# Macaron kernel on one core: the first feed-forward stage computes two gathered experts per token instead of all sixteen

## The chip, the cores and the metric

The kernel runs on one core of a Trainium2 chip. The metric is the device time of one execution in microseconds (us). TensorE (PE) multiplies matrices, VectorE (DVE), ScalarE (ACT) and GpSimd (POOL) work on rows, SyncE (SP) issues transfers; each executes its own instructions in order and waits on semaphores that others raise.

## The reference

The input is 8 sequences of 256 tokens with 128 channels, 2048 rows in all. Six stages follow each other: F0, AT, F0, F1, LA, F1 (the two halves of a macaron block, twice). F0 is the stage that the change rewrites; both uses of it have the same weights:

```
n = layernorm(x)
logits = n @ router_w.T                        # 16 experts
top_vals, top_idx = top_k(logits, 2)           # two experts for each token
w_full[token, top_idx] = sigmoid(top_vals)     # all other weights are zero
gate, up = split(n @ gate_up_w[e])             # for every expert e: 128 -> 2*128
moe = sum over e of w_full[:, e] * ((silu(gate) * up) @ down_w[e])
shared = (silu(n @ sg.T) * (n @ su.T)) @ sd.T  # inner width 256, for every token
x = x + 0.5 * (moe + shared)
```

AT is causal attention, F1 a feed-forward stage in which each expert chooses its tokens, LA a layer that interpolates rows at learned positions.

## The kernel before

All 2048 rows stay in SBUF (`x`). A chunk is 512 rows (four tiles of 128 tokens), and there are four chunks. F0 holds the 16 experts and the two halves of the shared layer as 18 units of weights, split into a high and a low f16 part (`guh`, `gul`, `wd16`), so that each product of f32 quality is three f16 matmuls (`matmul3`, L293). For each chunk and each unit (4 x 18 = 72 units in a use):

- `up` on PE (L447): three matmuls of 512 columns for the gate, three for the up part;
- `silu` on ACT (L565), then on DVE the product (L673), and for an expert the product with its gate row (L678), which `f0_sync` brings from DRAM spread over 128 partitions (L841); a gate row is zero for tokens that didn't choose the expert;
- `high_part` on ACT (L572) and `low_part` on POOL (L801) split the hidden rows into two f16 parts;
- `down` on PE, three units later (`LAG`): three matmuls of 512 columns (L472 to L475) that accumulate all 18 units of a chunk in one PSUM bank.

The chunk's result is copied, transposed back (L496) and added to `x` (L685). Normalisation (`begin0`, `finish0`, `scale_and_shift`, `normalise0`, `rows0`, `high0`, `low0`), routing (`logits`, `top_two`, `gates`) and the normalisation for the following stage are written by hand into the loop of an earlier chunk. `PREPS` numbers these preparations. In the first use the raw weights are also scaled and split beside chunk 0 (L598, L599, L719, L724, L806). SP issues every transfer.

In LA, `position` multiplies two small matrices per sample, and `result` (L1769) sums two halves with two matmuls.

Of the kernel before, what the change touches and what calls it, by code (L numbers as in the profile page):

```python
# [6 lines left out]
F32 = mybir.dt.float32  # L7
# [42 lines left out]
POSK = 2 * PIECES  # L50
PR, GR, DR = 3, 3, 4
# [27 lines left out]
def columns(i):  # L79
# [9 lines left out]
PREPS = ((0, 0), (0, 1), (0, 2), (1, 0), (0, 3), (1, 1), (1, 2), (1, 3),  # L89
         (2, 0), (2, 1), (2, 2), (3, 0), (2, 3), (3, 1), (3, 2), (3, 3))  # L90


def prep_no(stage, c):

    return PREPS.index((stage, c)) if (stage, c) in PREPS else stage * NC + c


def macaron_kernel(nc, a, out):

    ctx = ExitStack()  # L100
    with ctx:
# [23 lines left out]
        guh = sb("guh", [P, U0, 2 * HID], F16)  # L125
        gul = sb("gul", [P, U0, 2 * HID], F16)
        wd16 = sb("wd16", [P, 2, U0, C], F16)
# [20 lines left out]
        sg, su, hT = work[:, 0:2, :], work[:, 2:4, :], work[:, 4:6, :]  # L148

        rt = sb("rt", [P, 6, NT, E0])  # L150
        rs = sb("rs", [P, 6, NT])
# [3 lines left out]
        outT = sb("outT", [P, CHUNK])[:, :]  # L155
        gbuf = sb("gbuf", [P, 2, 2, CHUNK])[:, :, :, :]
        gring = [gbuf[:, 0], gbuf[:, 1], su]
        gts = sb("gts", [E0, CHUNK])
        th = sb("th", [P, TPC * E0])
        logit = sb("logit", [P, TPC, E0])[:, :, :]  # L160
        left = sb("left", [P, TPC, E0])[:, :, :]
        gate = sb("gate", [P, TPC, E0])[:, :, :]
# [13 lines left out]

        rawgu = part(U0 * 2 * HID).rearrange("p (u h) -> p u h", u=U0)
# [10 lines left out]

        cosd = part(TPB * HD).rearrange("p (t c) -> p t c", t=TPB)
# [7 lines left out]
        selS = part(WS * P // 2).bitcast(F16).rearrange("p (s l) -> p s l", s=WS)  # L197
# [7 lines left out]
        def flat(v):  # L205
            return v.rearrange("p a b -> p (a b)")

# [38 lines left out]
        wdnf = wd16[:, :, :, :].rearrange("p a u c -> p (a u c)").bitcast(F32)  # L246
        posT = wdnf[:, 0:NT * P // 2].bitcast(BF16)
        guf = guh[:, :, :].rearrange("p a b -> p (a b)").bitcast(F32)
        dxs = guf[:, 0:4 * CHUNK].rearrange("p (r m b t c) -> p r m b t c", r=2, m=2, b=BPC, t=TPB)
        glf = gul[:, :, :].rearrange("p a b -> p (a b)")  # L250
# [9 lines left out]
        tops = sb("tops", [BATCH // 2 * E1, 3, SEQ])  # L260
# [17 lines left out]
        gdr = nc.dram_tensor("gdr", [2 * NC, E0, CHUNK], F32)  # L278
# [31 lines left out]
        def statistics(dve, i, c):  # L310
            if isinstance(i, int) and i < NC:
                dve.wait_ge(s(f"ld_x{c}"), 16)
            for k, t in enumerate(slots(c)):
                nc.vector.bn_stats(stats[:, t:t + 1, :], x[:, ds(c * TPC + k, 1), :]).then_inc(s("stats"), 1)

        def moments(dve, i, c):
            wait_apart(dve, s("stats"), nth(i, TPC, TPC - 1))
# [4 lines left out]
        def normalise(dve, i, c, dst):  # L322
            dve.wait_ge(s("rstd"), nth(i, 1))
            for k, t in enumerate(slots(c)):
                last = nc.vector.tensor_scalar(dst(k), tile(x, c, k), mv[:, t, 0:1], rstd[:, t:t + 1],
                                               ALU.subtract, ALU.mult)
            last.then_inc(s("xn_ready"), 1)
# [7 lines left out]
        def inverse_deviation(pool, i, c):  # L335
            ts = slice(slots(c)[0], slots(c)[-1] + 1)
            nc.gpsimd.tensor_scalar(rvar[:, ts], mv[:, ts, 1], LN_EPS, None, ALU.add).then_inc(s("rvar"), 1)
            pool.wait_ge(s("rvar"), nth(i, 1))
# [21 lines left out]
        def split_act(act, dst, src, wait, n, name):  # L360
            act.wait_ge(s(wait), n)
            nc.scalar.activation(dst, src, ACT.Copy, scale=WSCALE).then_inc(s("hi_" + name), 1)

        def split_dve(dve, dst, src, hi, name, done):
            dve.wait_ge(s("hi_" + name), 1)
            nc.vector.scalar_tensor_tensor(dst, src, WSCALE, hi, ALU.mult, ALU.subtract).then_inc(s(done), 1)
# [9 lines left out]
        LAG = 3  # L376
        ORDER0 = tuple(range(E0, U0)) + tuple(range(E0))
        SH = U0 - E0

        def jobs0(use, c):  # L380

            return (8, 11, 14, 5) if use and c == NC - 2 else (6, 9, 12, 14)
        PAIRS0 = E0 // 2
        RING0 = 3

        def unit0(q, i):

            return q * U0 + i

        def gated_before(n):  # L390

            return n // U0 * E0 + max(0, n % U0 - SH)

        def wait_up_read(eng, n):

            if n % U0 < SH:
                eng.wait_ge(s("f0_hT"), n + 1)
            else:
                eng.wait_ge(s("f0_su"), gated_before(n) + 1)
# [27 lines left out]
        def begin0(dve, stage_, c):  # L427
            if stage_ == 0:
                dve.wait_ge(s(f"ld_x{c}"), 16)
            for t in slots(c):  # L430
                nc.vector.bn_stats(stats[:, t:t + 1, :], x[:, t:t + 1, :]).then_inc(s("stats"), 1)
# [4 lines left out]
        def scale_and_shift(pool, stage_, c):  # L436
# [5 lines left out]
            pool.wait_ge(s("rstd"), prep_no(stage_, c) + 1)  # L442
            nc.gpsimd.tensor_tensor(nmr[:, ts], nmean[:, ts], rstd[:, ts], ALU.mult).then_inc(s("mr_ready"), 1)  # L443

        def f0_tensor(pe, use, puse):
            def up(c, i):
                n, u, r = unit0(use * NC + c, i), ORDER0[i], unit0(use * NC + c, i) % 2  # L447
                cs = slice(c * CHUNK, (c + 1) * CHUNK)
                if i == 0:
                    pe.wait_ge(s("xT_ready"), XT0 + prep_no(puse, c) + 1)  # L450
                if n < U0 and i % 2 == 0:
                    pe.wait_ge(s("gu_split"), i // 2 + 1)
                if n >= 2:
                    pe.wait_ge(s("f0_sg"), n - 1)
                gs, us = slice(0, HID), slice(HID, 2 * HID)
                matmul3(pe, bank(r), guh[:, u, gs], gul[:, u, gs], xTh[:, cs], xTl[:, cs]).then_inc(s("f0_g"), 1)
                if n >= 2:
                    wait_up_read(pe, n - 2)
                if use and c == 0 and i == 1:
                    pe.wait_ge(s("logit0_out"), use * NC + 1)  # L460
                matmul3(pe, bank(2 + r), guh[:, u, us], gul[:, u, us], xTh[:, cs], xTl[:, cs]).then_inc(s("f0_u"), 1)

            def down(c, i):
                q = use * NC + c
                n, u = unit0(q, i), ORDER0[i]
                o, h = bank(5 + q % 2), unit0(q, i) % LAG
                if i == 0 and q >= 2:
                    pe.wait_ge(s("f0_out"), q - 1)
                if n < U0 and i % 2 == 0:
                    pe.wait_ge(s("dn_split"), i // 2 + 1)  # L470
                pe.wait_ge(s("f0_hh"), n + 1)
                nc.tensor.matmul(o, wd16[:, 1, u, :], hh[:, h, :], start=(i == 0), stop=False, skip_group_check=True)  # L472
                nc.tensor.matmul(o, wd16[:, 0, u, :], hh[:, h, :], start=False, stop=False, skip_group_check=True)  # L473
                pe.wait_ge(s("f0_hl"), n + 1)
                nc.tensor.matmul(o, wd16[:, 0, u, :], hl[:, h, :], start=False, stop=(i == U0 - 1),  # L475
                                 skip_group_check=True).then_inc(s("f0_down"), 1)

            def logits(c, after, b=7):
                pe.wait_ge(s("xT_ready"), XT0 + after)
# [1924 lines left out]
```

## Time and profile before

| | us |
|---|---|
| median of 3 runs (948.35 to 950.99) | 949.73 |
| profiled execution | 954.03 |
| its span, first to last instruction | 950.6 |
| mean granted TensorE clock (1 is 2.4 GHz) | 0.956 |

Busy shares of the span: PE 89%, DVE 72%, ACT 65%, POOL 53%; the DMA engines carried 84.81 MB. A matmul's busy time in the profile is longer than the distance between two matmuls, because they are pipelined; the pace is read from the start times. The first F0 runs from 0 to about 178 us, the second from 374 to about 548 us.

### The profile page before, as it was taken

The numbers are of one execution on the slowest core, as the hardware profiler recorded it, in microseconds if no ns is written. First come the engines' busy times: TensorE is split into PE (matmuls) and PEld (weight loads), VectorE is DVE, ScalarE is ACT, GpSimd is POOL, SyncE is SP. The second block draws the span as 40 slices with busy tenths as digits, with TensorE's granted clock in tenths as the row PEclk, the third lists the DMA queues.
The fourth block names the chain that finished last, engine by engine and source line by source line (L and its number), as shares of the span: only waits on it lengthen the run. The fifth ranks groups of instructions, "written<-read, shape, count | busy, mean of one in ns | idle before, by whom it ended". The sixth has DMA issues, their size and how long they took to land.

```text
span 950.6 us, 16975 instructions
## 1 busy us (share of the span) xinstructions
PE 850.4 (89%) x5520; PEld 508.8 (54%) x5520; DVE 680.0 (72%) x1636; ACT 614.0 (65%) x1315; POOL 506.9 (53%) x551
## 2 busy tenths in 40 slices
PE   5899998699999998899999687779999999997877
PEld 2344444367777776444444265645554554554656
DVE  4878666689999985668677867326577775789572
ACT  5776675578878875577676474846666565673645
POOL 4675665687777772575766544604233233343344
PEclk9999999999999999999999987989999998999789
DMA  4854223100000000634232000046686576672001
GB/s 135 292 164 139 106 92 110 44 1 1 2 1 2 1 1 1 202 104 138 84 135 89 22 2 2 1 126 152 180 182 171 132 163 175 151 163 54 1 13 34
DMA packets 34706, 84.81 MB, mean 89 GB/s; under 512 B 4150, under 2 KB 21174, under 8 KB 30518
## 3 DMA queue, kind: packets, MB, share of 16 engines
q1 hardware_dynamic: 34620, 83.74, 31.5%
q8 instruction: 44, 0.72, 0.3%
q14 instruction: 42, 0.34, 0.1%
HBM read 78.10 MB, written 5.64 MB: 88 GB/s over the span
## 4 chain that ended last, share of the span: by engine, by line
PE 53%; DVE 18%; POOL 9%; ACT 9%; issue 8%; DMA 1%; DVEq 0%; POOLq 0%; SPq 0%; ACTq 0%
PE psum L1791 13%; PE psum L295 5%; PE psum L297 5%; PE psum L296 5%; DVE psum L673 4%; POOL rt L801 4%; DVE work L678 4%; PE psum L951 3%; PE psum L1780 3%; PE psum L941 3%; ACT xn L414 2%; POOL rstd L339 2%; PE psum L952 1%; PE psum L963 1%; PE psum L965 1%
## 5 line engine op out<-in xcount | busy, mean ns | idle before, releaser
L801 POOL TENSOR_TENSOR rt<-work,rt 128x512 f16<-128x512 f32 x144 | 167.5, 1166 | 119.9 <-ACT rt L572 119.7
L1791 PE MATMUL psum<-arena,guh 128*128 128x512 f32 (+31 forms) x544 | 171.6, 438 | 5.0 <-DVE arena L2029 4.1
L1937 ACT ACTIVATE arena<-psum,shiftj 128x512 f32<-128x512 f32 (+31 forms) x272 | 118.7, 493 | 85.7 <-PE psum L1780 85.0
L572 ACT ACTIVATE rt<-work 128x512 f16<-128x512 f32 x144 | 90.3, 627 | 64.0 <-DVE work L678 61.2
L1791 PEld LDWEIGHTS psum<-arena,guh 128*128 128x128 f32 x544 | 92.9, 193 | 72.1 <-issue 48.1
L295 PE MATMUL psum<-xTh,gul 128*128 128x512 f16 (+1 forms) x300 | 116.6, 389 | 11.5 <-DVE psum L673 10.0
L296 PE MATMUL psum<-xTl,guh 128*128 128x512 f16 x288 | 111.8, 388 | 0.0
L297 PE MATMUL psum<-xTh,guh 128*128 128x512 f16 x288 | 111.7, 388 | 0.0
L673 DVE TENSOR_TENSOR psum<-work,psum 128x512 f32<-128x512 f32 x128 | 88.7, 693 | 31.7 <-ACT work L565 17.7
L565 ACT ACTIVATE work<-psum 128x512 f32<-128x512 f32 x144 | 84.5, 587 | 31.4 <-PE psum L297 31.0
L2155 POOL TENSOR_TENSOR lent<-lent,work 128x472 f32<-128x472 f32 (+6 forms) x42 | 45.5, 1083 | 95.0 <-DVE arena L2029 94.7
L2029 DVE TENSOR_SCALAR arena<-arena 128x1542 f32<-128x1542 f32 (+16 forms) x68 | 50.6, 744 | 49.9 <-ACT arena L1937 49.3
L1122 POOL TENSOR_TENSOR arena<-work,arena 128x512 f32<-128x512 f32 x64 | 81.3, 1271 | 5.0 <-DVE arena L1069 4.2
L678 DVE TENSOR_TENSOR work<-psum,gbuf 128x512 f32<-128x512 f32 x86 | 59.5, 692 | 19.3 <-DMA gbuf<-gdr 4.4
L2049 DVE TENSOR_TENSOR work<-psum,atw 128x512 f32<-128x512 f32 (+10 forms) x96 | 53.3, 564 | 12.8 <-PE psum L1791 7.4
L475 PE MATMUL psum<-rt,wd 128*128 128x512 f16 x144 | 55.7, 387 | 6.3 <-POOL rt L801 5.9
L414 ACT ACTIVATE xn<-x,nmr,rstd 128x128 f32<-128x128 f32 x96 | 39.4, 482 | 32.1 <-POOL nmr L443 32.1
L473 PE MATMUL psum<-rt,wd 128*128 128x512 f16 x144 | 55.6, 386 | 0.0
L472 PE MATMUL psum<-rt,wd 128*128 128x512 f16 x144 | 55.4, 385 | 0.1
L295 PEld LDWEIGHTS psum<-xTh,gul 128*128 128x128 f16 (+1 forms) x300 | 29.8, 99 | 47.6 <-DVE psum L673 15.3
L1065 DVE TENSOR_TENSOR work<-psum,arena 128x512 f32<-128x512 f32 x64 | 44.0, 688 | 12.1 <-ACT work L1005 11.4
L1620 POOL TENSOR_TENSOR arena<-work,arena 128x512 f16<-128x512 f32 x32 | 37.2, 1178 | 25.0 <-ACT work L1444 24.9
(236 smaller groups left out, 2056.8 us busy)
## 6 DMA issues: line engine op xcount, KB each, us to landing
atw<-wdr SPq DMA_DIRECT2D x32, 1024.0 KB, 8.2
gbuf<-gdr SPq DMA_DIRECT2D x43, 512.0 KB, 3.7
work<-gdr SPq DMA_DIRECT2D x21, 512.0 KB, 3.8
wdr<-work SPq DMA_DIRECT2D x32, 128.0 KB
arena<-in_L_ffn_gate_up_w SPq DMA_DIRECT2D x4, 512.0 KB, 6.3
x<-in_L_attn_x SPq DMA_DIRECT2D x4, 256.0 KB, 6.3
arena<-in_L_ffn_down_w SPq DMA_DIRECT2D x4, 256.0 KB, 6.8
atw<-in_L_ffn_w SPq DMA_DIRECT2D x1, 1024.0 KB, 5.3
```

The source lines that it names most:

```text
L295: nc.tensor.matmul(o, ll, rh, start=True, stop=False)
L296: nc.tensor.matmul(o, lh, rl_, start=False, stop=False)
L297: return nc.tensor.matmul(o, lh, rh, start=False, stop=True)
L414: last = nc.scalar.activation(xn[:, t, :], x[:, t, :], ACT.Identity, bias=nmr[:, t:t + 1], scale=rstd[:, t:t + 1])
L565: nc.scalar.activation(sg[:, n % 2, :], bank(n % 2), ACT.Silu, scale=1.0 / WSCALE).then_inc(s("f0_sg"), 1)
L572: nc.scalar.activation(hh[:, n % LAG, :], hT[:, n % 2, :], ACT.Copy).then_inc(s("f0_hh"), 1)
L673: nc.vector.tensor_tensor(bank(4), sg[:, r, :], bank(2 + r), ALU.mult).then_inc(s("f0_su"), 1)
L678: nc.vector.tensor_tensor(hT[:, r, :], bank(4), gring[p % RING0][:, (i - SH) % 2, :], ALU.mult).then_inc(s("f0_hT"), 1)
L801: nc.gpsimd.tensor_tensor(hl[:, n % LAG, :], hT[:, n % 2, :], hh[:, n % LAG, :], ALU.subtract).then_inc(s("f0_hl"), 1)
L1122: nc.gpsimd.tensor_tensor(qr[:, u, :], rpA[:, u % 2, :], rpB[:, u % 2, :], ALU.add).then_inc(s("rot_ready"), 1)
L1791: last = nc.tensor.matmul(pair(bank(4 + n % GR), lo, hi, len(PAIRS[i])), dxs[:, g // BPC % 2, int(right), g % BPC, jt, :], u, start=(m == ...
L1937: last = nc.scalar.activation(u, pair(bank(n % PR), lo, hi, len(PAIRS[i])), ACT.Relu, bias=shiftj[:, col:col + 1], scale=-1.0 if right els ...
```

## The change

In each use of F0 the two shared units still run for all chunks (8 units). The experts run on gathered rows. The tokens are taken in two halves of 1024. For a half, DVE works out from the routing masks where each of the 2048 (token, expert) pairs goes when rows are ordered by expert, each expert's rows beginning at a multiple of 128 (`positions`); this gives 32 tiles of 128 rows, some partly or wholly empty, and a table of 32 expert numbers (`tab`). POOL sends the normalised rows to DRAM with 16 indirect DMAs of 128 rows (`send_rows`). Four tiles make an expert unit, so there are 16 expert units in a use. For each, SP reads four expert numbers from `tab` into registers and loads the four tiles' weights (196,608 bytes each, from a DRAM copy of the split weights), then the 512 gathered rows. PE transposes the rows (`turn`), ACT and DVE split them, and `up` and `down` run tile by tile: 36 matmuls of 128 columns. ACT copies the result, SP stores it to DRAM, and POOL fetches each token's two rows with 16 indirect DMAs for a half (`fetch_rows`); DVE multiplies them by the gates and adds them to `x`. `low_part` moves from POOL to DVE. The preparation of the next stage stands behind the expert units instead of inside the loop. In LA, `position` does its two samples with one matmul, DVE adds the two halves before `result`, POOL clears `posT`, ACT copies the positions twice. The core of the diff, new lines only for new functions:

```diff
+        LAG = 2
+        RH = 3
+        WB = 4
+        SLOTS = 32
+        SU = NC * SH
+        HU = SLOTS // TPC
+        EU = HALVES * HU
...
         def f0_tensor(pe, use, puse):
+            def up(i):
...
+                    e = expert0(use, i - SU)
+                    pe.wait_ge(s("xg_split"), e + 1)
+                    pe.wait_ge(s(f"w_in{e % WB}"), 64 * (e // WB + 1))
+                    parts = tuple((wr[use][e % WB][:, t], slice(t * P, (t + 1) * P), xh2[:, e % 2, t * P:(t + 1) * P],
+                                   xl2[:, e % 2, t * P:(t + 1) * P]) for t in range(TPC))
...
+                    for w, cols, xh, xl in parts:
+                        last = matmul3(pe, bank(2 * k + r)[:, cols], w[:, hi], w[:, lo], xh, xl)
+                    last.then_inc(s(name), 1)
...
+            def unit(i):
+                up(i)
+                if i >= LAG:
+                    down(i - LAG)
...
+            def turn(e):
+                g = expert0(use, e)
+                pe.wait_ge(s(f"xg_in{g % 2}"), 16 * (g // 2 + 1))
+                if g:
+                    pe.wait_ge(s("xg_split"), g)
+                for t in range(TPC):
+                    last = nc.tensor.transpose(bank(4)[:, t * P:(t + 1) * P], xgb[:, g % 2, t * P:(t + 1) * P], ident[:, :])
+                last.then_inc(s("xg_turned"), 1)
...
+            ranks(1)
+            turn(0)
+            for e in range(EU):
+                if e + 1 < EU:
+                    turn(e + 1)
+                unit(SU + e)
...
+            for i in range(UN - LAG, UN):
+                down(i)
+            rows0(pe, puse + 1, 0, done)
+            rows0(pe, puse + 1, 1, ("xT_ready", XT0 + prep_no(puse + 1, 0) + 1))
...
         def f0_scalar(act, use, puse):
...
+            for e in range(EU):
+                if e >= LAG + 1:
+                    copy_result(e - LAG - 1)
+                if e + 1 < EU:
+                    high_rows_of(e + 1)
+                high_part(SU + e - 1)
+                silu(SU + e)
...
         def f0_vector(dve, use, puse):
...
+            gates(2)
+            gates(3)
+            positions(1)
+            low_rows_of(0)
+            for e in range(EU):
+                if e + 1 < EU:
+                    low_rows_of(e + 1)
+                low_part(SU + e - 1)
+                hidden(SU + e)
...
         def f0_gpsimd(pool, use, puse):
+            def send_rows(h):
...
+                for t in range(TH):
+                    for k in range(2):
+                        nc.gpsimd.indirect_dma_start(xgd[h].ap(), bass.IndirectOffsetOnAxis(ap=idx[:, h, t, k:k + 1], axis=0),
+                                                     xn[:, h * TH + t, :], None).then_inc(s(f"x_sent{h}"), 16)
+            def fetch_rows(h, between):
+                for r in range(2):
+                    pool.wait_ge(s(f"y_stored{r}"), 16 * (H + 1) * HU // 2)
+                for t in range(TH):
+                    if t % TPC == 0 and H:
+                        pool.wait_ge(s("f0_added"), (H - 1) * HC + t // TPC + 1)
+                    for k in range(2):
+                        nc.gpsimd.indirect_dma_start(yb[:, t, k, :], None, ygd[h].ap(),
+                                                     bass.IndirectOffsetOnAxis(ap=idx[:, h, t, k:k + 1], axis=0)
+                                                     ).then_inc(s(f"y_back{t // TPC}"), 16)
+                    between(t)
...
         def f0_sync(sp, use, between):
+            def load(e):
+                g, h = expert0(use, e), e // HU
...
+                if g >= WB:
+                    sp.wait_ge(s("f0_down"), unit0((g - WB) // EU, SU + (g - WB) % EU) + 1)
+                for t in range(TPC):
+                    j = e % HU * TPC + t
+                    expert = sp.value_load(tab[0:1, h, j:j + 1], min_val=0, max_val=E0 - 1)
+                    sp.dma_start(wr[use][g % WB][:, t, :],
+                                 whl.ap()[ds(expert, 1)].rearrange("o p w -> (o p) w")).then_inc(s(f"w_in{g % WB}"), 16)
+                if e % HU == 0:
+                    sp.wait_ge(s(f"x_sent{h}"), 2 * TH * 16 * (use + 1))
+                if g >= 2:
+                    sp.wait_ge(s("xg_turned"), g - 1)
+                src = xgd[h].ap()[e % HU * CHUNK:(e % HU + 1) * CHUNK].rearrange("(t p) c -> p t c", p=P)
+                sp.dma_start(xgb[:, g % 2, :].rearrange("p (t c) -> p t c", c=C), src).then_inc(s(f"xg_in{g % 2}"), 16)
+            def store(e):
+                sp.wait_ge(s("y_copied"), g + 1)
...
+            for e in range(EU):
+                load(e)
+                if e >= LAG + 1:
+                    store(e - LAG - 1)
+                between(e)
```

## Rows read from the trace of the kernel before

**Rows 1.** Windows by stage: engines' busy us (instructions), granted clock, DMA share, GB/s.
```profile
0.00:177.84 177.84, 156.09 (x773) 72.87 (x773) 124.56 (x288) 115.74 (x223) 110.33 (x120) 0.99 0.44 141
374.14:548.50 174.36, 158.48 (x783) 72.36 (x784) 127.85 (x294) 110.48 (x208) 105.29 (x106) 0.95 0.32 105
626.00:893.00 267.00, 247.29 (x1148) 138.69 (x1148) 182.18 (x385) 157.55 (x358) 86.54 (x89) 0.96 0.61 147
```
**Rows 2.** Page, chain that ended last: share of the span by engine.
```profile
PE 53%; DVE 18%; POOL 9%; ACT 9%; issue 8%; DMA 1%; DVEq 0%; POOLq 0%; SPq 0%; ACTq 0%
```
**Rows 3.** PE timeline (start, us, operation): one unit, both stage ends.
```profile
151.34 0.38 PE L295 MATMUL psum<-xTh,gul 128*128 128x512 f16 x1
153.28 0.38 PE L295 MATMUL psum<-xTh,gul 128*128 128x512 f16 x1
...
177.84 0.38 PE L295 MATMUL psum<-atw,xTl 128*128 128x512 f16 x1
...
548.50 3.62 PE L1289 MATMUL psum<-arena 128*128 128x512 f16 x8
```
**Rows 4.** PE timeline in F1: 24 matmuls of 128 columns, own weights each.
```profile
600.11 0.22 PE L1354 MATMUL psum<-w,arena 128*128 128x128 f16 x1
...
601.45 0.22 PE L295 MATMUL psum<-lent,w1l 128*128 128x128 f16 x1
```
**Rows 5.** PE timeline at the start of AT, after an idle stretch.
```profile
184.01 1.11 PE L408 MATMUL psum<-ident,xn 128*128 128x128 f32 x4 [1.73 <-ACT xn L414]
184.92 0.63 PE L295 MATMUL psum<-atw,xTl 128*128 128x512 f16 x1
185.35 0.63 PE L296 MATMUL psum<-atw,xTh 128*128 128x512 f16 x1
...
187.03 0.38 PE L297 MATMUL psum<-atw,xTh 128*128 128x512 f16 x1
```
**Rows 6.** Groups by line: operation, count, busy us, mean ns, idle before.
```profile
L425 DVE TENSOR_TENSOR xTl<-psum,xTh 128x512 f16<-128x512 f32 x20 | 13.7, 683 | 13.7 <-ACT xTh L420 13.5
L1214 DVE MAX8 top<-tops 32x8 f32<-32x256 f32 x32 | 13.2, 411 | 0.6
L669 DVE SCALAR_TENSOR_TENSOR work<-work,psum 128x512 f32<-128x512 f32 x16 | 10.9, 679 | 19.7 <-ACT work L565 14.1 <-POOL rt L801 5.6
L806 POOL TENSOR_TENSOR gul<-arena,guh 128x512 f16<-128x512 f32 x9 | 10.8, 1205 | 6.1 <-ACT guh L598 6.1
L724 DVE SCALAR_TENSOR_TENSOR wd<-arena,wd 128x256 f16<-128x256 f32 x9 | 6.0, 668 | 0.3 <-ACT wd L599 0.2
L719 DVE TENSOR_SCALAR arena<-arena 128x512 f32<-128x512 f32 x9 | 4.9, 541 | 3.8 <-DMA arena<-in_L_ffn_down_w 3.4 <-DMA arena<-in_L_ffn_shared_down_w 0.4
L579 ACT ACTIVATE outT<-psum 128x512 f32<-128x512 f32 x8 | 4.7, 588 | 6.5 <-PE psum L475 6.5
```
**Rows 7.** Timeline, opening: routing of a chunk on DVE, normalisation on POOL and ACT.
```profile
6.25 0.23 POOL L440 TENSOR_SCALAR nmean<-mv 128x4 f32<-128x4 f32 x1 [5.36 <-DVE mv L319]
8.32 1.65 ACT L414 ACTIVATE xn<-x,nmr,rstd 128x128 f32<-128x128 f32 x4 [2.68 <-POOL nmr L443]
...
13.25 0.22 DVE L696 COPY logit<-psum 128x64 f32<-128x64 f32 x1 [0.65 <-PE psum L297]
...
14.80 0.20 DVE L705 TENSOR_SCALAR left<-left 128x64 f32<-128x64 f32 x1
```
**Rows 8.** Transfers: issues, KB each, median us from issue to landing.
```profile
out_x<-x SPq DMA_DIRECT2D x4, 256.0 KB, 2.3
gdr<-gts SPq DMA_DIRECT2D x8, 32.0 KB, 1.6
```
**Rows 9.** SP timeline: two issues, one behind the other.
```profile
381.99 0.90 SPq L841 DMA_DIRECT2D gbuf<-gdr  x2
```
**Rows 10.** Window in the opening: the DMA engines full (share, GB/s last).
```profile
22.00:30.00 8.00, 5.54 (x19) 2.02 (x18) 5.15 (x8) 4.18 (x10) 4.91 (x5) 0.79 1.06 322
```
**Rows 11.** Chain of waits in LA: the two-half result of a chunk.
```profile
706.79 1.81 PE psum L1769 x16
```

More of the change, by code:

```diff
@@ L553, in f0_tensor @@
-            for i in range(U0 - LAG, U0):
-                down(NC - 1, i)
-                if use and i == U0 - LAG:
-                    choice_ranks(pe, 0, 7)
-            turn_result(NC - 1, ("rank_ready", 1) if use else ("vo_split", 2))
+                pe.wait_ge(s("small_split"), SMALL["rw"])
+            else:
+                pe.wait_ge(s("at_done"), 1)
+            logits(0, 3 if use else 7)
+            q = use * NC
+            rows0(pe, puse, 1, ("logit0_out", q + 1))
+            logits(1)
@@ new lines, in f0_scalar @@
+            silu(3)
+            high_part(2)
+            high0(act, puse, 3)
+            if use == 0:
+                high_weights(7)
+                high_weights(8)
+            silu(4)
+            high_part(3)
+            gate_tanh(3)
+            for i in range(5, SU):
+                silu(i)
+                high_part(i - 1)
+            high_rows_of(0)
+            for e in range(EU):
[5 more added lines that the diff above has]
+                silu(SU + e)
+                if use == 0 and e in (3, 6):
+                    fold_scalar(act, e // 3 - 1)
+                if e % 2 and e // 2 < NC:
+                    side(e // 2)
@@ L786, in f0_vector @@
-            if use == 0:
-                fold_vector(dve, 1)
-            if use:
+            gates(1)
+            positions(0)
+            if use == 0:
+                low_weights(2)
+            low_part(0)
+            moments0(2)
+            if use == 0:
+                scale_weights(3)
+                scale_weights(4)
+            low_part(1)
+            moments0(3)
+            low0(dve, puse, 2)
+            if use == 0:
+                scale_weights(5)
+                low_weights(3)
+                scale_weights(6)
+                low_weights(4)
@@ new lines, in f0_vector @@
+            hidden(2)
+            route(2)
+            if use == 0:
+                scale_weights(7)
+                low_weights(5)
+                scale_weights(8)
+                low_weights(6)
+            hidden(3)
+            low_part(2)
+            low0(dve, puse, 3)
+            hidden(4)
+            low_part(3)
+            route(3)
+            if use == 0:
+                low_weights(7)
+                low_weights(8)
+            for i in range(5, SU):
+                hidden(i)
+                low_part(i - 1)
+                if i % 2:
+                    add_shared(i // 2 - 2)
@@ new lines, in f0_vector @@
+            gates(2)
[7 more added lines that the diff above has]
+                hidden(SU + e)
+                if e in (0, 2):
+                    add_shared(2 + e // 2)
+                if use == 0 and e in (3, 6):
+                    fold_vector(dve, e // 3 - 1)
+            low_part(UN - 1)
+            for c in range(HC):
+                add_result(c)
+                begin0(dve, puse + 1, c)
+                finish0(dve, puse + 1, c)
@@ L789, in f0_vector @@
+            low0(dve, puse + 1, 0)
+            low0(dve, puse + 1, 1)
+            if use:
+                choice_shift(dve, 0, 7)
+                choice_probs(dve, 0)
+                choice_copy(dve, 0, 7)
+                for k in range(TOPK // 8):
+                    choice_top(dve, k)
+                choice_gates(dve, 0)
                 choice_slots(dve, 0, 7)
+            add_result(2)
+            begin0(dve, puse + 1, 2)
+            finish0(dve, puse + 1, 2)
+            low0(dve, puse + 1, 2, 4 if use else 7)
```

842 lines of the change are left out of this document (439 added, 403 removed).

## The prediction

> **What bounds the kernel now.** I read the stage windows first, then the chain that ended last, then the timeline of PE. The windows [rows 1] show that in both uses of F0 PE is busy for about 156 of 178 us at a granted clock of 0.95 to 0.99, that is at its upper level of 2.4 GHz, with the other engines below that and the DMA engines at 0.32 to 0.44. The chain [rows 2] gives PE 53% of the span. In the timeline a unit begins 1.94 us after the one before it [rows 3]: nine matmuls of 512 columns at 0.215 us, without a gap. So F0 is a stream of 72 units on PE, 72 x 1.94 = 140 us of its 175 us, and whatever makes PE wait is paid in full. The first use ends where AT's first matmul starts, at 177.84, the second where F1's does, at 548.50 [rows 3].
>
> **What the change takes from PE.** A use keeps 8 shared units (15.5 us) and gets 16 expert units for 64. Their matmuls have 128 columns and weights of their own, but that costs no pace: in F1 24 such matmuls take 1.34 us, 0.056 us each [rows 4]. A warm expert unit is 36 x 0.056 = 2.0 us, and four transposes before it about 0.9 us. The PE work saved is 64 x 1.94 - 16 x 2.9 = 78 us a use. The question is whether PE gets its operands at that pace.
>
> **The period of an expert unit.** It does not, by the order of the code. Before unit e, PE executes `turn(e+1)`, which waits for the gathered rows of e+1. SP issues these behind the four weight loads of e+1, and `load(e+1)` begins with a wait for `down(e-3)` (the ring of four weight buffers). PE does `down(e-3)` at the end of unit e-1. So from the third unit on nothing is fetched ahead: unit e-1 ends, SP loads e+1, PE turns e+1, and only then does unit e run. The unit's own operands lie ready all that time. In SP's order there is also `store(e-3)` ahead of `load(e+1)`; it waits for ACT's copy of the unit that just ended. One period is:
>
> - the copy on ACT, 0.59, as L579 [rows 6]; the store's issue, 0.45, half of two issues in 0.90 [rows 9];
> - four times a register load and an issue. The trace has no register load. Its bounds are 0 and the 1.6 us of the shortest transfer from issue to landing [rows 8]; I take the middle, 0.8, as an estimate. 4 x (0.8 + 0.45) = 5.0;
> - the rows' issue, 0.45, and landing: 2.3 for a transfer of the same 256 KB [rows 8], and 0.6 behind the last weight tile (0.197 MB at the 322 GB/s of a full stretch [rows 10]), 2.9;
> - `turn` 1.1 and the 36 matmuls 2.9. PE has then been idle for 9 us. At the start of AT, after idling, four transposes took 1.11 and matmuls came every 0.43 us, half the pace (1.2 GHz), from 184.01 until about 187.03 [rows 5]. So the transposes and 18 matmuls run at 0.107, the rest at 0.056.
>
> The sum is 13.4 us. The Trainium skill (DMA: Bandwidth & Descriptors, Latency and other measured facts) gives a register load from memory a floor of about 0.6 us; by that the period would be 12.6 and the forecast 19 us lower; no row here shows one.
>
> Twelve loads of a use (e = 4 to 15) are gated in this way: 12 x 13.4 = 161 us. The last unit and the last two `down` add 7 us.
>
> **Before the expert units.** First use: DVE carries the routing. Its work up to the end of the second `positions` is 4.6 us to the first rows, nine weight steps of 0.54 + 0.67, four chunks' statistics (1.3 each, an estimate from the six small operations of a chunk), four `low0` at 0.68, four routings of 1.75 (13.25 to 15.00), eight `hidden` at 0.68, seven `low_part` (0.68 as L425, its nearest row, since it now runs on DVE), and two `positions` (22 operations like those of a routing, 6 us each, an estimate) with small ones: 55 us [rows 6, 7]. Waits on the chain POOL, ACT, PE, ACT for a new chunk (2.1 + 1.65 + 1.2 [rows 7]) bring it to about 68. Meanwhile POOL has its nine splits of 1.2 [rows 6] and can send at about 55. An indirect DMA of 128 rows is not in the trace: below, SP's 0.45 for an issue; above, 2.3, if each cost its round trip [rows 8, 9]. I take 1.2, what POOL's own full-width operation L806 costs [rows 6]. 16 x 1.2 + 1.6 gives 76 for the first half; the second half is sent beside the first expert units. Three ungated loads, 5.4 us each, then put the third expert unit at 97. The last `down` ends at 97 + 161 + 7 = 265.
>
> The Trainium skill (the same page and section) puts a GpSimd DMA's first byte at about 1 us, for emission; with 1.0 instead of 1.2 the forecast is 13 us lower; no row here shows it.
>
> Second use: no weights to split. From 374 the same counts give the end of the second `positions` at 421, POOL sends from 399.5 to 418.5, and the third expert unit starts at 441; the last `down` ends at 441 + 168 = 609.
>
> **Behind them.** Before, 1 to 2 us lay between the last `down` and the next stage, because the next stage's normalisation was woven into the loop. Now the last store lands 3.3 us after the end, POOL fetches 16 times 1.2 with two normalisations of 2 us in between (26.6 in all), a third one, ACT's 1.65 and PE's and ACT's turn follow: AT starts at 265 + 31 = 296, 118 us later than before. In the second use F1's first choice of tokens (some 12 us of DVE: sixteen selections of 0.41, L1214 and its like [rows 6], and the softmax) and its one-hot rows stand in the same tail and end it at 48 us: 609 + 48 = 657, 108 us later.
>
> **The rest.** In LA eight of a chunk's 16 result instructions go (1.81 us, on the chain [rows 11]): 4 x 0.9 = 4 us gained. The added halves on DVE (8 times 0.35, half of L425's 0.68 for half its columns [rows 6]) hide beside PE there, as does POOL's clearing (DVE 182 and POOL 87 of 267 us [rows 1]); uncovered, both would cost 5. `position` keeps its columns: nothing. The DMA traffic, 1.3 MB for a unit at 322 GB/s, is 4.1 us [rows 10] and hides in the period.
>
> **The sum.** Against the profiled 954.0: 954 + 118 + 108 - 4 = 1176. That execution lies 4.3 us above the median of the runs, so I expect 1170.
>
> **The rivals.**
>
> 1. *The loads run ahead after all*, so that units come at PE's pace (3.0 us, warm) or the DMA engines' (4.1). This is the other side: 24 gated periods less 13.4 + 3.0 give 1170 - 250 = 920, and it decides at a period of 4.2 us, where the gain on PE just pays for the heads and tails; at 4.1 it is 947. For it: four weight buffers, and SP has little else to do. Against it: the wait stands ahead of the loads, and the rows are issued last. 6%.
> 2. *Register loads cost nearly nothing*: the four weight loads are issued in 1.8 us, their 0.79 MB then hold back the rows by another 0.6, and the period is 10.8: 1170 - 62 = 1108. For it: SP's issues are back to back in the trace. Against: a load must read memory before its DMA can be issued. 22%.
> 3. *POOL becomes the bound*: an indirect DMA costs 2.3. The sends delay both expert loops by 17 and the exposed fetches both tails by 18: +70, 1240. The Trainium skill speaks for this side (SBUF — State Buffer, Who interferes with whom: a DVE operation in a two-port mode, or one with two SBUF inputs against a GpSimd read, blocks GpSimd for its whole length). The trace neither excludes nor prices it for an indirect DMA. 20%.
>
> The forecast itself has 50%, and 2% stay for what I have not seen.
>
> **How the numbers follow.** A period that is wrong by 1 us moves the result by 24 us, an indirect DMA by 1 us moves it by 63. The forecast's own range is a period of 12 to 15.5: 1135 to 1220. Rivals 2 and 3 widen it to 1075 and 1255; below lie rival 1 and a cheap register load together with cheap sends. 0.3%, 3 us, is about what a measurement of this kernel can tell from no change. Only rival 1 comes near or under the old time: faster 0.05, same 0.01, slower 0.94.
>
> **What would show it.** In the changed profile: between two expert units PE idle for 8 to 10 us, released by the DMA of the gathered rows; granted clock well below 0.95 in the expert stretch; SP's loads starting right after ACT's copy; 13 us from one silu to the next; DVE and ACT idle for two thirds of it; after the last `down` some 20 us in which POOL alone issues. A period of 3 to 5 us, or PE waiting for weights rather than rows, would make the prediction wrong; so would a tail without POOL.

## The result, and the profile after

The changed kernel takes 1203.6 us (four runs, 1201.4 to 1205.4) against 949.9 us (four runs): 1.266 times as long, 95% interval 1.262 to 1.269. Its profiled execution took 1201.4 us, span 1199.4. The forecast of 1170 had direction and mechanism; it is 34 us short.

The stage windows, columns as in [rows 1]: first use of F0, its expert stretch alone, second use, the same 267 us of LA.

```profile
0.00:307.11 307.11, 102.26 (x894) 85.67 (x895) 92.68 (x284) 76.07 (x149) 91.95 (x113) 0.66 0.46 135
111.43:264.00 152.57, 50.47 (x448) 47.87 (x448) 22.95 (x35) 29.37 (x52) 18.69 (x19) 0.62 0.37 105
506.25:803.94 297.69, 100.48 (x906) 84.18 (x906) 92.64 (x291) 71.49 (x136) 84.93 (x98) 0.63 0.31 90
880.00:1147.00 267.00, 246.96 (x1060) 134.94 (x1061) 191.09 (x408) 163.78 (x370) 85.70 (x89) 0.97 0.62 147
```

PE is busy for 102 us in the first use instead of 156 [rows 1], and the use takes 307 us instead of 178. Its granted clock fell from 0.99 to 0.66; no engine and no DMA share is near full in the expert stretch. LA looks as before.

The chain that ended last (page), then the stage ends in PE's timeline, which answer to [rows 3]:

```profile
PE 46%; DVE 11%; SPq 10%; issue 9%; DMA 8%; ACT 8%; POOL 8%; POOLq 0%; DVEq 0%; ACTq 0%
```

```profile
307.11 0.63 PE L307 MATMUL psum<-atw,xTl 128*128 128x512 f16 x1
...
803.94 3.57 PE L1500 MATMUL psum<-arena 128*128 128x512 f16 x8 [2.64 <-DVE arena L1730]
```

SP's queue and DMA have come into the chain (10% and 8%; [rows 2] had 0 and 1). The first use ends 129.3 us later than before (307.11 - 177.84). The second begins at 506.25 and takes 297.7 us instead of 174.4, 123.3 more. AT takes 2.8 us more, F1 and LA together 6.6 less.

One period of an expert unit in the timeline, all engines:

```profile
182.14 1.11 PE L556 MATMUL psum<-ident,work 128*128 128x128 f32 x4 [8.65 <-DMA work<-xgd]
183.04 0.31 PE L307 MATMUL psum<-xh,arena 128*128 128x128 f16 x1
183.15 0.31 PE L308 MATMUL psum<-xl,arena 128*128 128x128 f16 x1
...
186.34 0.39 PE L519 MATMUL psum<-lent,rt 128*128 128x128 f16 x4
186.76 0.60 ACT L640 ACTIVATE ysb<-psum 128x512 f32<-128x512 f32 x1 [1.60 <-PE psum L519]
187.38 0.38 SPq L1038 DMA_DIRECT2D ygd<-ysb  x1
188.53 3.68 SPq L1022 DMA_DIRECT2D lent<-whl  x4
192.25 0.43 SPq L1029 DMA_DIRECT2D work<-xgd  x1
...
195.51 1.12 PE L556 MATMUL psum<-ident,work 128*128 128x128 f32 x4 [8.79 <-DMA work<-xgd]
```

Each step waits for the one above it: transposes and matmuls 4.62, copy 0.62, store and first register load 1.15, weights 3.72, rows 3.26, together 13.37 us, and PE is idle for 8.8 of them. Over the 12 periods from the fourth turn of a use to its last the mean is 13.88 in the first use (97.40 to 264.00) and 13.81 in the second. The waits by engine give the sum over both uses (us, times, longest):

```profile
PE psum L556 <- DMA work<-xgd: 268.3, 32, 17.2
```

The head of the second use on POOL, and the tail of the first on PE:

```profile
528.28 0.23 POOL L454 TENSOR_SCALAR nmean<-mv 128x4 f32<-128x4 f32 x1 [18.85 <-DVE mv L333]
...
536.99 1.13 POOL L964 DMA_INDIRECT xgd<-xn,idx  x1 [0.56 <-issue]
538.42 0.96 POOL L964 DMA_INDIRECT xgd<-xn,idx  x1 [0.30 <-issue]
```

```profile
272.75 0.39 PE L519 MATMUL psum<-lent,rt 128*128 128x128 f16 x4
287.23 1.11 PE L420 MATMUL psum<-ident,xn 128*128 128x128 f32 x4 [14.10 <-ACT xn L426]
...
306.20 1.11 PE L420 MATMUL psum<-ident,xn 128*128 128x128 f32 x4 [10.91 <-ACT xn L426]
```

The positions of the first half were there at 523.0 (DVE, L822), but POOL normalises two more chunks before it sends, and DVE takes their statistics only behind the positions. In the tail PE waits for the fetch and the normalisations.

### The profile page after: what moved, and what is told of

Its sections match the earlier page's. It is cut to its first block, busy times and chain, and to the rows that moved or that the text cites. A ratio compares the mean times of both kernels' runs of the same rounds, so it can differ in the third digit from the quotient of the medians.

```text
span 1199.4 us, 17464 instructions
## 1 busy us (share of the span) xinstructions
PE 733.7 (61%) x5604; PEld 526.3 (44%) x5604; DVE 621.8 (52%) x1652; ACT 538.9 (45%) x1175; POOL 468.8 (39%) x537
## 4 chain that ended last, share of the span: by engine, by line
PE 46%; DVE 11%; SPq 10%; issue 9%; DMA 8%; ACT 8%; POOL 8%; POOLq 0%; DVEq 0%; ACTq 0%
PE psum L1997 11%; DMA work<-xgd 8%; SPq L1021 4%; PE psum L307 4%; PE psum L308 4%; PE psum L309 4%; SPq L1022 4%; PE psum L1986 3%; PE psum L1161 3%; POOL xgd L964 3%; PE psum L556 2%; ACT xn L426 2%; PE psum L1151 2%; POOL rstd L346 2%; DVE x L762 1%
## 5 line engine op out<-in xcount | busy, mean ns | idle before, releaser
L556 PE MATMUL psum<-ident,work 128*128 128x128 f32 x128 | 34.2, 419 | 268.3 <-DMA work<-xgd 268.3
L742 DVE TENSOR_TENSOR xl<-psum,xh 128x512 f16<-128x512 f32 x32 | 22.1, 692 | 305.5 <-ACT xh L633 305.5
L1997 PE MATMUL psum<-arena,wall 128*128 128x512 f32 (+31 forms) x544 | 169.9, 435 | 5.4 <-DVE arena L2238 3.8
L556 PEld LDWEIGHTS psum<-ident,work 128*128 128x128 f32 x128 | 22.0, 210 | 274.9 <-DMA work<-xgd 274.9
L976 POOL DMA_INDIRECT yb<-ygd,idx x64 | 61.2, 957 | 188.0 <-DVE x L762 109.7
L1997 PEld LDWEIGHTS psum<-arena,wall 128*128 128x128 f32 x544 | 92.1, 191 | 73.5 <-issue 51.0
L964 POOL DMA_INDIRECT xgd<-xn,idx x64 | 65.1, 1017 | 19.7 <-issue 19.7
L420 PEld LDWEIGHTS psum<-ident,xn 128*128 128x128 f32 x80 | 12.2, 190 | 120.3 <-ACT xn L426 108.8
L2258 DVE TENSOR_TENSOR work<-psum,atw 128x512 f32<-128x512 f32 (+10 forms) x96 | 53.3, 566 | 12.2 <-DMA atw<-wdr 7.1
L437 DVE TENSOR_TENSOR xTl<-psum,xTh 128x512 f16<-128x512 f32 x20 | 13.8, 688 | 73.5 <-ACT xTh L432 73.5
L1275 DVE TENSOR_TENSOR work<-psum,arena 128x512 f32<-128x512 f32 x64 | 44.1, 689 | 12.0 <-ACT work L1215 11.3
L731 DVE SCALAR_TENSOR_TENSOR work<-work,psum 128x512 f32<-128x512 f32 x48 | 32.9, 685 | 29.2 <-ACT work L611 23.4
L1279 DVE TENSOR_TENSOR arena<-psum,arena 128x256 f32<-128x256 f32 x128 | 47.8, 415 | 0.0
L1986 PE MATMUL psum<-wall,arena 38*128 38x512 bf16 (+14 forms) x136 | 46.3, 343 | 1.5 <-ACT arena L2113 1.5
```

What stands on the lines that cost most here:

```text
L556: last = nc.tensor.transpose(bank(4)[:, t * P:(t + 1) * P], xgb[:, g % 2, t * P:(t + 1) * P], ident[:, :])
L964: nc.gpsimd.indirect_dma_start(xgd[h].ap(), bass.IndirectOffsetOnAxis(ap=idx[:, h, t, k:k + 1], axis=0), xn[:, h * TH + t, :], None).then_ ...
L976: nc.gpsimd.indirect_dma_start(yb[:, t, k, :], None, ygd[h].ap(), bass.IndirectOffsetOnAxis(ap=idx[:, h, t, k:k + 1], axis=0)).then_inc(s( ...
L1986: nc.tensor.matmul(pair(bank(n % PR), lo, hi, len(PAIRS[i])), selS[0:POSR + POSK, i, :], posT[:, 0:len(PAIRS[i]), g * SEQ + lo:g * SEQ + h ...
L1997: last = nc.tensor.matmul(pair(bank(4 + n % GR), lo, hi, len(PAIRS[i])), dxs[:, g // BPC % 2, int(right), g % BPC, jt, :], u, start=(m == ...
L2258: nc.vector.tensor_tensor(pair(o, lo, hi, k), pair(bank(4 + n % GR), lo, hi, k), wring[:, block_ % WR, at:at + k, lo:hi], ALU.mult).then_i ...
```

## The experiments

Each starts from the changed kernel (1203.6) and was measured beside the kernel before, whose median stayed at 950.7 to 952.5; differences of 3 us or less between kernels mean little here. e9 has six runs, e10 and e12 have twelve, the others two.

**e1, rows ahead of the weights**, in SP's `load(e)`:

```diff
+                if e:
+                    rows(e)           # wait xg_turned, issue xgd -> xgb
                 if g >= WB:
                     sp.wait_ge(s("f0_down"), ...)
...                                    # four register loads and weight issues
-                (the same issue here)
```

> The rows of a unit are issued ahead of its four weight loads (from the second unit of a use on) instead of behind them; everything else is as in the changed kernel, 1203.6 us. Theory (a serial chain: ACT's copy, the store's issue, four register loads and weight issues, the rows' issue and landing, turn, matmuls): PE waits for the rows, which now start 4.4 us earlier (0.77 + 3.68), while the weights land beside the turn and the unit before. The mean period falls from 13.85 to about 9.4 us, 24 gated loads times 4.4 = 106 us: 1098. Rival A (the period is the time to move 1.3 MB for a unit, whatever the order): the same bytes, no change, 1203. Rival B (the weights are what PE really waits for, the rows only land last by chance): PE's idle time moves from the transposes to the first matmul of a unit, gain under 25 us, 1180 to 1203.

Measured 1087.2. SP and PE in its timeline:

```profile
546.60 0.41 PE L519 MATMUL psum<-lent,rt 128*128 128x128 f16 x4
547.04 0.60 ACT L640 ACTIVATE ysb<-psum 128x512 f32<-128x512 f32 x1 [1.74 <-PE psum L519]
547.66 0.38 SPq L1045 DMA_DIRECT2D ygd<-ysb  x1
548.09 0.51 SPq L1017 DMA_DIRECT2D work<-xgd  x1
549.67 3.64 SPq L1033 DMA_DIRECT2D lent<-whl  x4
551.14 1.11 PE L556 MATMUL psum<-ident,work 128*128 128x128 f32 x4 [4.13 <-DMA work<-xgd]
```

The transposes now start while the weights are still being issued, and the mean period is 9.6 and 9.5, as the theory has it. That is 103 us of the 116; the units ahead of the gated ones gave most of the rest (from the first turn of a use to the fourth 11.9 us instead of 16.4). The bytes are the same, so rival A is out; PE still waits for rows, so B is out.

**e2, the expert numbers read ahead:** SP loads the next unit's four registers before it waits for the store.

```diff
                 load(e, numbers)
+                if e + 1 < EU:
+                    numbers = numbers_of(e + 1)    # four value_load
                 if e >= LAG + 1:
                     store(e - LAG - 1)
```

> SP reads the four expert numbers of the next unit into registers ahead of the wait for the store, so that the four weight issues follow one another without a register load between them. Theory (a register load stops SP for about 0.7 us, and four of them lie in the chain of a unit): 4 x 0.45 = 1.8 us instead of 4.45, less 0.6 by which the rows may now land behind the weights: 2.0 to 2.65 a period, 24 times: 1140 to 1155. Rival (the register load is nearly free and an issue whose address is in a register takes 0.9 to 1.1 us itself): the loads are only moved, the four issues still take 3.6 us, 1190 to 1203.

Measured 1165.8, between the two: 38 us, 1.6 a period (12.2).

```profile
601.54 0.38 SPq L1042 DMA_DIRECT2D ygd<-ysb  x1
602.12 1.95 SPq L1026 DMA_DIRECT2D lent<-whl  x4
604.11 0.44 SPq L1033 DMA_DIRECT2D work<-xgd  x1
...
608.48 1.11 PE L556 MATMUL psum<-ident,work 128*128 128x128 f32 x4 [7.60 <-DMA work<-xgd]
```

From the end of the store's issue to the rows' issue are 2.19 us instead of 4.49 (187.76 to 192.25): a register load is 2.30 / 4 = 0.58 us. The rows, closer behind the weights, land later: in this unit 4.37 us after their issue, on average 4.1 (23 of the gated units; one more took 6.9) instead of 3.5 (24) in the changed kernel. So the 0.6 of the theory for this loss was right, and 2.30 - 0.65 gives the 1.6 of a period. What the theory had too large is the gain from the loads, 2.65 against 2.30.

**e3, PE runs the unit first:**

```diff
+                unit(SU + e)
                 if e + 1 < EU:
                     turn(e + 1)
-                unit(SU + e)
```

> PE executes unit e ahead of the transposes of e+1 instead of behind them. Theory with the store in the chain: unit e no longer waits, but ACT's copy of unit e-2 stands in ACT's order behind the rows' copy of e+1, so SP's store and the next loads start only after turn(e+1): turn 1.1 + three ACT operations 1.65 + copy 0.6 + store 0.4 + 0.77 + 3.68 + 0.43 + landing 2.7 = 11.3 us a period instead of 13.85, 24 times: 1143. Rival (PE's order alone ties the units together; once unit e runs at once, two units share one load's latency, period about 8): 1063. Second rival (the matmuls are hidden already and PE's order doesn't matter): 1203.

Measured 1168.4, periods 12.5 and 12.3. SP's stores, and what ACT does ahead of the first:

```profile
605.68 0.38 SPq L1038 DMA_DIRECT2D ygd<-ysb  x1
617.07 0.38 SPq L1038 DMA_DIRECT2D ygd<-ysb  x1
```

```profile
602.51 0.59 ACT L611 ACTIVATE work<-psum 128x512 f32<-128x512 f32 x1
602.99 0.63 ACT L1070 ACTIVATE w1h<-atw 128x512 f16<-128x512 f32 x1
...
605.06 0.59 ACT L640 ACTIVATE ysb<-psum 128x512 f32<-128x512 f32 x1
```

This pair of stores is 11.4 us apart, as the theory has it (11.3). Behind units 1, 3, 5 and 7 of a use ACT also splits weights of a later stage (in the second use L1070 and L1071, four operations, 2.07 us) ahead of the copy; with PE's order turned nothing covers them. I had left them out. They are a part of the difference: the last six periods of the second use, which have none, average 11.7. That PE's order alone ties the units together (1063) is refuted.

**e4, a fetch issued twice:** in the first use each gather of the first half, in the second each of the second half, the copy into a spare buffer; whatever waits for a fetch waits for both copies.

> Each indirect DMA of the first half's fetch in the first use, and of the second half's fetch in the second use, is issued twice (the second copy goes to a spare buffer). Theory (POOL pays about 1.26 us for an indirect DMA by itself; the first half's fetch lies in POOL's idle time beside the expert units, the second half's in the tail that sets the end): first use +0, second use 16 x 1.26 = +20 us, 1224. Rival A (an indirect DMA costs its round trip or its transfer, so that a second one beside it is nearly free): +0 to +5, 1203 to 1209. Rival B (the fetch beside the expert units disturbs them, by DMA or port): the first use gets longer too, over 1235.

Measured 1216.5, +13. An instruction keeps its pitch of 1.25 us beside its double (764.05, 765.30), so POOL pays for each by itself and rival A is out:

```profile
764.05 0.94 POOL L982 DMA_INDIRECT wall<-ygd,idx  x1 [0.31 <-issue]
765.30 0.94 POOL L978 DMA_INDIRECT yb<-ygd,idx  x1 [0.30 <-issue]
```

The second use is 11.4 us longer, not 20. F1's choice on DVE waits for the second chunk's normalisation on POOL, and only eight of the sixteen gathers stand ahead of that:

```profile
784.56 0.24 POOL L454 TENSOR_SCALAR nmean<-mv 128x4 f32<-128x4 f32 x1
...
791.61 0.23 DVE L1399 TENSOR_REDUCE softs<-psum 128x8 f32<-128x64 f32 x1 [0.90 <-PE psum L309]
```

In the changed kernel these two start at 772.45 and 779.49, and its last `down` is 3.2 us earlier: the choice starts 8.9 us later, for eight doubles. The other eight run beside the choice. The last 2.4 us are DVE's add of the third chunk behind the choice, 4.7 us instead of 2.3 (see the last section). The first use is 3.3 us longer in this run; e6, which leaves the first use as it was, is 3.5 us late at the last turn of it, so this can't be told from chance. Rival B (over 1235) is out.

**e5, rows ahead of the store's wait:** `rows(e + 1)` stands right behind the weights of `e`.

> The rows of the next unit are issued right behind a unit's weights, ahead of the wait for the store (the first rows of a use stay where they were). Theory: PE no longer waits for rows but for weights, which still start only after ACT's copy and the store (0.6 + 0.4), take 0.77 + 3.68 to issue and 2.2 to land; two units share this latency: (7.7 + 4.3) / 2 = 6.0 us a period, while SP is busy 5.6 us of it. 24 x (13.85 - 6.0) = 188 us: 1015. Rival (rows alone: what the rows' place costs was already gained by issuing them ahead of the weights, 1087; the copy and store in front of them were hidden): period 9.4, 1080 to 1090. Second rival (DMA engines full): 1.3 MB in 6 us is 217 GB/s, under the 322 GB/s of the opening, but if the expert stretch can't reach it the period stays over 7: above 1040.

Measured 1032.3; periods 7.2 and 7.1, not 6.0. The theory's step "PE no longer waits for rows" was wrong. The sum of its waits for rows, and one of them in the timeline:

```profile
PE psum L556 <- DMA work<-xgd: 117.8, 27, 16.1
```

```profile
549.83 0.44 SPq L1017 DMA_DIRECT2D work<-xgd  x1
...
553.99 0.66 PE L556 MATMUL psum<-ident,work 128*128 128x128 f32 x4 [1.51 <-DMA work<-xgd]
```

The rows are issued behind 0.79 MB of weights and land 4.2 us later. The period is over 7, as the second rival (DMA engines full) has it, but the time is under its 1040, and e8 moves the same bytes in 5.2 us a unit, so the DMA engines don't set it here.

**e6, 36 dummy matmuls in PE's gaps** (second use, 11 gaps):

```diff
+                if use and 4 <= e and e + 1 < EU:
...
+                    for _ in range(36):
+                        nc.tensor.matmul(bank(7), wall[:, E0, 0:HID], xTh[:, 0:CHUNK], start=True, stop=True)
                 if e + 1 < EU:
                     turn(e + 1)
```

> In the second use PE executes 36 matmuls of 512 columns, whose result nothing reads, in each of 11 gaps between expert units (ahead of the transposes of units 5 to 15). Theory (PE is cold because it idles; transposes and most of a unit's matmuls then run at half pace, 4.6 us instead of 2.7): the dummies take 7.8 us of an 8.7 us gap, PE stays at its upper clock, 1.9 us less in each of 11 periods: 1183, granted clock of the stretch near 0.95. Rival (the pace is set by the operands or by the semaphores, not by the clock): transposes 1.11 and matmuls 0.107 as before, 1203. Second rival (the dummies themselves run at half pace, 15.5 us): the gap is overrun, 11 x 6 = +66, 1270.

Measured 1187.1. The windows from the turn of unit 5 on, changed kernel and e6, and one unit of e6:

```profile
607.19:745.05 137.86, 47.42 (x400) 44.53 (x401) 19.77 (x30) 27.01 (x48) 19.67 (x20) 0.62 0.36 103
```

```profile
612.28:734.60 122.32, 107.48 (x761) 62.17 (x761) 19.06 (x30) 26.02 (x48) 19.68 (x20) 0.97 0.41 117
```

```profile
650.10 0.66 PE L556 MATMUL psum<-ident,work 128*128 128x128 f32 x4 [1.03 <-DMA work<-xgd]
...
652.39 0.39 PE L519 MATMUL psum<-arena,rt 128*128 128x128 f16 x4
```

PE executes 761 matmuls and transposes instead of 400, and the stretch gets 15.5 us shorter: from the turn to the last matmuls 2.29 us instead of 4.32 (607.19 to 611.51). So the lower clock is a consequence of the idling and costs some 1.5 us of a period; it is not its cause.

**e7, statistics ahead of the positions** (DVE, second use): `moments0(2)` and `moments0(3)` moved ahead of `route(1)`.

> In the second use DVE does the statistics of the third and fourth chunk ahead of the second chunk's routing and the first half's positions, not behind them. Theory (POOL normalises those chunks ahead of its sends and waits 18.9 us for their statistics, so the sends start at 537 though the positions are there at 523): the positions end 2.6 us later, the sends start at about 525.5, and the head is 11 us shorter: 1192. Rival (the head is carried by DVE, PE and ACT; POOL's wait is not what ends last): within 3 us of 1203.

Measured 1187.9: 16 us, more than the 11 expected. The sends start at 524.11 instead of 536.99, and now wait for the positions:

```profile
524.11 1.13 POOL L968 DMA_INDIRECT xgd<-xn,idx  x1 [4.30 <-DVE idx L822]
```

**e8 to e12, how far the order alone goes.** e8 puts three edits together, whose shares it doesn't separate: SP issues weights alone and reads numbers ahead; ACT issues rows and stores; e7's move.

```diff
                     copy_result(e - LAG - 1)
+                    store(act, use, e - LAG - 1)
                 if e + 1 < EU:
                     high_rows_of(e + 1)
+                if e + 3 < EU:
+                    rows_in(act, use, e + 3)
```

> Three edits at once, results as the reference: SP issues only weights and reads the next unit's numbers ahead of its ring wait; rows (three units ahead, as soon as their buffer is free) and stores are issued on ACT's queue; in the second use the third and fourth chunk's statistics stand ahead of the positions as before in the experiment on them (-16). Theory: the chain of a unit is cut to ring wait, four issues 1.95, landing 2.2, unit 3 to 4.5, shared by two units (about 4.1), and SP's own work becomes the bound, 1.95 + 4 x 0.62 = 4.4; I take 4.8 a period, 24 x (13.85 - 4.8) = 217, less 16: 970. Rival (what bounds the period of 6.8 with rows ahead of the store is landing and PE at half clock, not SP): period 6.5 to 6.8, 1010 to 1018. Second rival (DMA issues on ACT hold up its copies and PE with them): period over 5.5, above 990.

Measured 976.4; periods 5.1 and 5.3, near the theory's 4.8. That SP's own work sets them, as the theory has it, is not shown. e9 adds the first half's results (DVE) behind units 14 and 15 and normalises them (POOL) ahead of the second fetch:

> As the kernel with two queues, and in both uses DVE adds the first half's results and takes their statistics behind units 14 and 15 instead of behind the last low part, and POOL normalises these two chunks ahead of the second half's fetch, not within it. Theory (the tail of 34 and 50 us holds work that needs only the first half): the first tail falls to the last store 4, eight fetches 10, the third chunk's add, statistics and norm 8: 22 to 24, and in the second the choice runs beside the fetch: 12 + 20 = 32 less than the kernel with two queues, 938 if that gives 970, and under the kernel before. Rival (the first half's fetch ends too late at the shorter period, so DVE waits inside the loop and the units behind it are delayed by what the tail gains): within 10 us of the kernel with two queues.

Measured 961.1 (956.2 to 967.5), 15 us of the 32: in the profiled executions 4 from the first tail, 11 from the second. In the first the third chunk's normalisation still stood behind all sixteen fetches (193.31, its statistics there at 188.5). e10 moves this normalisation, DVE's add of this chunk (second use) and nine of the first sixteen sends; e11 leaves the sends where they were:

> As the kernel with two queues and the early adds (961.1), with three more moves, results as the reference. In the first use POOL issues nine of the first half's sixteen sends in its idle time before and between the weight splits (it idles from 25 to 36 us, the positions are there at 30.8), seven behind them: the first turn at about 70 instead of 82.7, 12 us. In both uses POOL normalises the third chunk within the second half's fetch, as soon as its statistics are there (188.5 instead of 193.3 in the first use, 4.5 us). In the second use DVE adds the third chunk's results in the middle of the choice, not behind it (6 us). Theory (head and tail of a use are paid in full, and what stands in them is the order of POOL and DVE): 961 - 12 - 4.5 - 6 = 938, faster than the kernel before at 951. Rival (the weights' way to DRAM and back sets the first unit, not the sends): the head gains under 4 us, 946 to 952, the same as before.

> The same without the sends moved: the two moves in the tails alone. Theory: 961 - 4.5 - 6 = 950. Rival (the choice's end moves back by what the third chunk gains, and the third chunk's norm delays the rest of the fetch): 957 to 963.

Measured 949.4 and 957.6. The sends gave 8 of 12 us. Of the tails' 10.5 the medians show 3.5, less than the spread of e9's own runs. In the profiled executions the second use is 6 us shorter than in e9, as expected, and so is the first tail: from the end of the last `down` to AT 25.1 us instead of 29.2. But e11's expert units of the first use, which nothing changed, end 3.8 us later, and AT takes 2.4 longer; in it the fourth chunk's rows come 11.5 us after the start instead of 9.0. e10 is 0.998 of the kernel before (0.997 to 1.000), inside the 0.3% that the prediction takes for no change. What is near full now, in one us of a burst and over the stretch:

```profile
107.00:108.00 1.00, 0.00 (x0) 0.00 (x0) 0.34 (x1) 0.60 (x1) 0.28 (x1) 1.00 1.07 353
...
80.00:160.00 80.00, 53.51 (x635) 51.00 (x633) 35.65 (x66) 39.44 (x70) 31.50 (x33) 0.80 0.88 268
```

The DMA share is 0.88 over the stretch, above 1 in the bursts. e12 reads two units' numbers at a time, so that their weight issues stand together:

> As the kernel with head and tail moved (949.4; 951 before), but SP reads the expert numbers of two units at a time behind every second unit's weights, so that the eight weight issues of two units stand together: in the trace of that kernel units run in pairs, a pair takes 11 to 12 us, the DMA engines are full for 8 of them, and 2.5 us of register loads lie between the first and the second unit's issues. Theory (the burst of 2.6 MB for a pair starts late; it should be under way at once): the second unit's weights are issued 2.5 us earlier, but the DMA engines are already full by then, so 1 to 1.5 us a pair, 12 to 14 pairs: 932 to 937, about 1.5% under the kernel before. Rival (the DMA engines are full in the burst and the order of issues within it is worth nothing): 946 to 952. Second rival (the loads then stand before a pair's first issue, where they delay it): over 952.

Measured 954.2 (1.003 of the kernel before, 1.001 to 1.006), 5 us more than e10 and over the 952 of its second rival: nothing gained and a little lost. That the loads ahead of a pair's first issue cost it, as this rival says, is not shown. That the bytes are the bound by then (1.3 MB a unit) is argued from the DMA share alone: no run cut them.

## Why the prediction was right, and where it was short

In the profiled executions the change costs 247.4 us (1201.4 - 954.0), forecast 222: 25.4 short, the first use 11.3, AT 2.8, the second use 15.3, less 2.6 in F1 and LA and 1.4 outside the span. The other 8 to the medians' 34: the forecast took off 6 for the profiled run before, which stands 4 above its median, and the profiled run after stands 2 below its own.

- **PE's work falls and the period replaces it.** Right. Only the order of issues separates e1 and e5 from the changed kernel, and they give back 116 and 171 us.
- **The period's terms.** Forecast 13.4, shown unit 13.37, but in part by offsetting errors. Weights with register loads: 5.0, measured 4.49; the load is 0.58 (e2), not 0.8. The Trainium skill (DMA: Bandwidth & Descriptors, Latency and other measured facts) has about 0.6 us, and here the trace agrees. Turn and matmuls: 4.0, measured 4.62, and 5.0 in the second use, where all 36 matmuls of a unit run at half clock and not 18; in the unit shown it is some 30. Rows: 3.35, measured 3.26 here, 3.5 on average and up to 4.40. With SP's own loads between units in the first use (five issues behind the fourth, and a period of 16.2) and the slower matmuls in the second the mean is 13.85: 5 us a use.
- **The heads.** First use: sends from 55, measured 55.5; an indirect DMA 1.2, measured 1.25 to 1.27; third unit at 97, measured 97.9. Second use: the third unit 66.9 us after the start, measured 73.5. This is the step whose mechanism was wrong: I took the counts of the first use for the second and did not see that POOL, with no weights to split, would wait for two chunks' statistics. e7 shows the cause and gives back more than the 7.
- **The tails.** 31 and 48, measured 34.0 and 49.6; the last unit with its downs 7, measured 8.2 and 8.3. In the second tail the number is near partly by luck: the forecast puts all sixteen gathers ahead of the choice, but eight of them (10 us) run beside it, as e4 shows, and other steps took that much longer.
- **LA** -4: from its first matmuls to those of the F1 behind it 255.9 us before (625.3 to 881.2) and 249.1 after (883.6 to 1132.7), 6.8 less; the two F1 come out even (+2.9 and -2.7). Which of LA's edits gave it was not separated.
- **The rivals.** 1 (loads run ahead) is refuted for this order. In e8 the loads run ahead by another order. By the rival's own rule (947 at a period of 4.1, 24 us for each us) its mean of 5.2 gives 974, measured 976. That they are so near is luck: the rule lacks the 23 us by which the forecast was short outside the period, and e8 holds the 16 of e7. 2 (register loads nearly free): 0.58, not 0. 3 (POOL bound, 2.3 us): 1.25, and a gather kept that pitch beside its double.

## What to carry to other kernels

A ring of buffers fetches ahead only if its wait, and every instruction queued ahead of that wait on the issuing engine, can pass before the last unit ends: follow the release back through the copy, the store and the order on PE before counting buffers. When a change makes an engine's work smaller, work out the period again from issue to landing, with a register load and an issue for each transfer whose address is looked up, before counting the saved work as time. Small operations moved behind a long chain on one in-order engine hold up another engine's whole queue; look for them in the use where the usual cover is missing.

## What the hardware showed that I had not expected

- A register load from memory on SP costs 0.58 us and an issue 0.45 to 0.5; SP alone needs 4.4 us for a unit's four tiles.
- An indirect DMA of 128 rows holds POOL for 0.95 us plus 0.30, gather or scatter, and doubled gathers don't overlap.
- In e9 one of DVE's adds, 0.35 us else, took 2.88, just while POOL ran two two-input operations (columns of the first row: ns min/median/max, first and last start):

```profile
L769 DVE SCALAR_TENSOR_TENSOR x<-yb,gsel,x x16: 337/347/2880, 552.2 to 568.8; 128x128 f32<-128x128 f32 x16
```

```profile
554.37 2.26 POOL L1496 TENSOR_TENSOR arena<-xn,arena 128x512 f16<-128x512 f32 x2
```

The add reads both inputs from SBUF; the Trainium skill (SBUF — State Buffer, Who interferes with whom) says that such a DVE operation contends with a GpSimd read and that the later one blocks. The row agrees with it. In e4 one add of the third chunk took 2.76 us beside the same two POOL operations (806.51, 2.27 us); in the changed kernel, where they don't meet, no add takes over 0.354. It was not isolated further:

```profile
L762 DVE SCALAR_TENSOR_TENSOR x<-yb,gsel,x x8: 337/343/2760, 805.0 to 809.4; 128x128 f32<-128x128 f32 x8
```
